# Row maxima first on the queue, a lead of eleven units, seven banks at the end, and all second-choice adds on GpSimd

## The edit

The first half's maxima of batch 0 are sent ahead of the loads of batch 1, and each of the three parts goes in one DMA for both parities instead of two. `LEAD` falls from 12 to 11, and the prologue is told in units instead of pairs, with the transpose of the first maxima after the second tile of unit 8. From unit 5 of the last batch the ring takes the three banks of `max_ps` in as well. Four chunks are transposed and copied at the end of the attention block. In the last stage GpSimd makes the sum of first and second choice for every chunk (before: for seven of sixteen), and of a chunk's four tiles ScalarE normalises three and GpSimd one (before: two each).

```diff
-LEAD = 12
+LEAD = 11
+DEEP_UNIT = 5
+SOONER = 4
-    AT = {"norm1": 2, "outT": 3, "max1": 4, "proj": 6, "q": 7, "k": 9, "norm0": 10, "max0": 12, "v": 14}
+    AT = {"norm1": 2, "outT": 3, "max1": 5, "proj": 7, "q": 8, "k": 10, "norm0": 11, "max0": 13, "v": 15}
...
+    DEEP_FROM = len(RING) * (BATCH - 1) + exp_place[GROUP * DEEP_UNIT]
+    DEEP = [(DEEP_FROM + i) % RING_BANKS for i in range(RING_BANKS)] + list(range(RING_BANKS, RING_BANKS + BANKS))
+
+    def bank_no(n):
+
+        return n % RING_BANKS if n < DEEP_FROM else DEEP[(n - DEEP_FROM) % len(DEEP)]
+
+    def bank_at(b, place):
+        no = bank_no(len(RING) * b + place)
+        return ring_ps[:, no, :] if no < RING_BANKS else max_ps[:, no - RING_BANKS, :]
...
             sp.wait_ge(mpart3, 2 * b + half + 1)
-            for parity in range(2):
-                for n in range(PARTS):
-                    row = RG * parity + TAIL + n
-                    sp.dma_start(q_tail[c][row:row + 1, half * HP:(half + 1) * HP, :],
-                                 max_part[half][HP * ST * parity:HP * ST * (parity + 1), n, :]).then_inc(mrow_in[half], 16)
+            for n in range(PARTS):
+                row = TAIL + n
+                sp.dma_start(q_tail[c][row:row + RG + 1:RG, half * HP:(half + 1) * HP, :],
+                             max_part[half][:, n, :]).then_inc(mrow_in[half], 16)
...
         sp.wait_ge(tails_set, 4)
+        rows(0, 0, 0)
         stack_load(sp, 1, 1, 0, (0, 1))
         stack_load(sp, 1, 1, 1, (0, 1))
-        rows(0, 0, 0)
...
-        for pair in range(LEAD // 2):
-            if pair == 0:
+        for m in range(LEAD):
+            if m == 0:
                 pe.wait_ge(first_in, 64)
...
-            for t in range(ST):
+            for i in range(2):
                 for slot in range(2):
-                    score_max(0, 0, pair, t, slot)
-            if pair == HP:
-                pe.wait_ge(misc_rd, PRO - 1)
-                t_max(0, 0, spare_bank)
+                    score_max(0, 0, m // 2, m % 2 * 2 + i, slot)
+                if m == 2 * HP and i == 0:
+                    pe.wait_ge(misc_rd, PRO - 1)
+                    t_max(0, 0, spare_bank)
...
+        def sooner_T(k):
+
+            pe.wait_ge(first_normed, k + 1)
+            if k >= SPARE_BANK:
+                pe.wait_ge(sooner_rd, k - SPARE_BANK + 1)
+            for t in range(ST):
+                mm = nc.tensor.transpose(ring_ps[:, k % SPARE_BANK, t * P:(t + 1) * P], z[:, k * ST + t, 0:E], ident[:, :])
+            mm.then_inc(sooner_wr, 1)
+
         pe.wait_ge(misc_rd, end)
+        sooner_T(0)
         t_norm(BATCH - 1, 1, spare_bank)
+        sooner_T(1)
         pe.wait_ge(misc_rd, end + 1)
         t_outT(1, spare_bank)
+        sooner_T(2)
         pe.wait_ge(misc_rd, end + 2)
         t_proj(spare_bank)
+        sooner_T(3)
...
+        keep_sooner(0)
         invert(end, spare_bank)
         normalise(BATCH - 1, 1, 1, spare_bank)
         first_norm(BATCH - 2)
+        keep_sooner(2)
+        keep_sooner(3)
...
-NORM_TILES = ST // 2
+NORM_TILES = ST - 1
...
-        def add_second(j):
-
-            k = ROOTS[j][0]
+        def add_second(k):
+
             pool.wait_ge(sum_load[k % RING_LOADS], 32 * (k // RING_LOADS + 1))
             nc.gpsimd.tensor_tensor(loaded(k, 0), loaded(k, 0), loaded(k, 1), ALU.add).then_inc(second_added, 1)
...
-        add_second(0)
+        for k in range(*ROOTS[0]):
+            add_second(k)
         for j, (first, end) in enumerate(ROOTS):
-            if j + 1 < PAIRED:
-                add_second(j + 1)
+            if j + 1 < len(ROOTS):
+                add_second(ROOTS[j + 1][0])
             root(j, slice(first * ST, end * ST))
+            if j + 1 < len(ROOTS):
+                add_second(ROOTS[j + 1][0] + 1)
             if j > 0:
                 for k in range(*ROOTS[j - 1]):
                     normalise(k, j - 1)
...
-        for k in range(CHUNKS):
+        for k in range(SOONER, CHUNKS):
             chunk_T(k)
...
-            if k % 2 == 0 and k < 2 * PAIRED:
-                dve.wait_ge(second_added, k // 2 + 1)
-            else:
-                dve.wait_ge(sum_load[k % RING_LOADS], 32 * (k // RING_LOADS + 1))
-                step(vec.tensor_tensor(zb, zb, loaded(k, 1), ALU.add))
+            dve.wait_ge(second_added, k + 1)
             vec.tensor_tensor(zb, zb, loaded(k, 0), ALU.add).then_inc(sums_added, 1)
```

More of the change, by code:

```diff
@@ L37, with attention @@
 UNITS = NG * ST
+DEEP_UNIT = 5
+SOONER = 4
 EPS = 1e-5
 TWO_ONES = 1.0 + 0x3F80 / 2.0 ** 23
-def attention(nc, ctx, block, x_dram, wqkv_dram, wout_dram, xT_dram, ident, ident_dram, z, moments, rstd, attn_last, w_r, early_loads, choice_rows, zero):
+def attention(nc, ctx, block, x_dram, wqkv_dram, wout_dram, xT_dram, ident, ident_dram, z, moments, rstd, attn_last, w_r, early_loads, choice_rows, zero, x1T_sooner):
     def sb(name, shape, dt):
@@ L128, in attention @@
     rstd_done = sem("rstd_done")
+    first_normed = sem("first_normed")
+    sooner_wr = sem("sooner_wr")
+    sooner_rd = sem("sooner_rd")
     x_tok = x_dram.rearrange("b (t p) e -> b p t e", p=P)
-    AT = {"norm1": 2, "outT": 3, "max1": 4, "proj": 6, "q": 7, "k": 9, "norm0": 10, "max0": 12, "v": 14}
+    AT = {"norm1": 2, "outT": 3, "max1": 5, "proj": 7, "q": 8, "k": 10, "norm0": 11, "max0": 13, "v": 15}
     STATS, AGGREGATE = AT["k"], AT["v"]
@@ L145, in maxima_for @@
         if u < H - LEAD:
-            return b, c, (u + LEAD) // 2
+            return b, c, (u + LEAD) // 2, (u + LEAD) % 2 * 2
         if b < BATCH - 1:
-            return b + 1, 1 - c, (u - (H - LEAD)) // 2
+            return b + 1, 1 - c, (u + LEAD - H) // 2, (u + LEAD - H) % 2 * 2
         return None
@@ L164, in attention @@
     task_place = {i: p for p, (kind, i) in enumerate(RING) if kind == "misc"}
+    DEEP_FROM = len(RING) * (BATCH - 1) + exp_place[GROUP * DEEP_UNIT]
[5 more added lines that the diff above has]
+        return ring_ps[:, no, :] if no < RING_BANKS else max_ps[:, no - RING_BANKS, :]
     def exp_bank(b, n):
-        return ring_ps[:, (len(RING) * b + exp_place[n]) % RING_BANKS, :]
+        return bank_at(b, exp_place[n])
     def task_bank(b, u):
-        return ring_ps[:, (len(RING) * b + task_place[u]) % RING_BANKS, :]
+        return bank_at(b, task_place[u])
+    spare_bank = ring_ps[:, SPARE_BANK, :]
     def first_bank(n):
         return ring_ps[:, (SPARE_BANK - n) % RING_BANKS, :]
-    spare_bank = ring_ps[:, SPARE_BANK, :]
     def last_in_bank(b, place):
[L179 to L183, removed]
+        n = len(RING) * b + place
+        for m in range(n - 1, max(n - 3 * len(DEEP), 0) - 1, -1):
+            of, (kind, i) = m // len(RING), RING[m % len(RING)]
+            if bank_no(m) == bank_no(n) and (kind == "exp" or has(TASK[i], of)):
                 return kind, of, i
-            place -= RING_BANKS
-        return None, 0, 0
+        return "max" if bank_no(n) >= RING_BANKS else None, 0, 0
     def before_bank(n):
@@ L400, in claim @@
                 pe.wait_ge(misc_rd, tasks_before(of, i) + 1)
+            elif kind == "max":
+                pe.wait_ge(max_done, TILES_B * BATCH)
             else:
@@ L470, in score_tail @@
             if u % (UNITS // 2) == 0 and j == 0:
-                pe.wait_ge(mrow_in[u // (UNITS // 2)], 96 * b + 96)
+                pe.wait_ge(mrow_in[u // (UNITS // 2)], 48 * b + 48)
             nc.tensor.matmul(exp_bank(b, n), k_tail[c][rows_of(j % 2), 2 * g + j // 2, t * P:(t + 1) * P],
@@ L498, in _ @@
         pe.wait_ge(load_ident, 16)
-        for pair in range(LEAD // 2):
-            if pair == 0:
+        for m in range(LEAD):
+            if m == 0:
                 pe.wait_ge(first_in, 64)
-            elif pair == SOON:
+            elif m == 2 * SOON:
                 stacks_ready(0, 0, 0)
-            elif pair == HP:
+            elif m == 2 * HP:
                 stacks_ready(0, 0, 1)
-            for t in range(ST):
+            for i in range(2):
                 for slot in range(2):
-                    score_max(0, 0, pair, t, slot)
-            if pair == HP:
-                pe.wait_ge(misc_rd, PRO - 1)
-                t_max(0, 0, spare_bank)
+                    score_max(0, 0, m // 2, m % 2 * 2 + i, slot)
+                if m == 2 * HP and i == 0:
+                    pe.wait_ge(misc_rd, PRO - 1)
+                    t_max(0, 0, spare_bank)
         def chunk(b, c, u, i, ahead):
-            t = u % 2 * 2 + i
             score_exp(b, c, u, 2 * i)
             if ahead is not None:
-                score_max(*ahead, t, 0)
+                score_max(*ahead[0:3], ahead[3] + i, 0)
             score_tail(b, c, u, 2 * i)
@@ L520, in chunk @@
             if ahead is not None:
-                score_max(*ahead, t, 1)
+                score_max(*ahead[0:3], ahead[3] + i, 1)
             score_tail(b, c, u, 2 * i + 1)
@@ L551, in body @@
                 ahead = maxima_for(b, c, u)
```

(64 more changed lines are left out.)

## The computation

```python
x = layernorm(x + attention(x, w_qkv, w_out))     # x: 16 x 512 x 128, 16 heads of 8
x = layernorm(x + ffn(x, ...))

def attention(x, w_qkv, w_out):
    q, k, v = split(x @ w_qkv)
    return (softmax(q @ k.T / sqrt(8)) @ v) @ w_out

def ffn(x, Wr, W1, b1, W2, b2, fw1, fb1, fw2, fb2):   # 8192 tokens
    scores, experts = top_2(softmax(x @ Wr))           # of 8 experts, normalised
    y_fb = gelu(x @ fw1 + fb1) @ fw2 + fb2
    for e in range(8):
        # the first 320 tokens that chose e get the expert's row, weighted and added;
        # a token that overflows takes y_fb and no later expert
        ...
    return y
```

## The kernel as it stood

| What | Value |
|---|---|
| median of 3 runs | 1004.79 us (1004.15 to 1008.35) |
| the profiled execution: time, span | 1005.38 us, 1003.3 us |
| TensorE matmul busy | 955.4 us (95%) |
| VectorE busy | 868.6 us (87%) |
| ScalarE busy | 705.0 us (70%) |
| GpSimd busy | 254.9 us (25%) |
| 20 to 60 us: granted TensorE clock | 0.50 |
| 45 to 60 us: TensorE busy, DMA share | 6.07 of 15 us, 0.90 |
| 75 to 690 us: granted TensorE clock | 1.00 |
| 980 to 1003 us: VectorE, GpSimd busy | 18.84 and 17.83 of 23 us |
| first pair of the last stage: the last statistics instructions (line 1566) | start at 955.49 us, take 0.65 us |

### One profiled run, no edit

How to read it: one execution, slowest core, us unless ns; L and a number is a source line. 1 busy time by engine, 2 the same in 40 slices (tenths; PEclk the granted TensorE clock), 3 DMA queues, 4 the chain that set the end, 5 groups by cost and what they waited for, 6 DMA issues and landing times. The chain is left out here.

```text
span 1003.3 us, 18763 instructions
## 1 busy us (share of the span) xinstructions
PE 955.4 (95%) x6840; PEld 363.7 (36%) x6840; DVE 868.6 (87%) x1905; ACT 705.0 (70%) x1390; POOL 254.9 (25%) x278
## 2 busy tenths in 40 slices
PE   3969999999999999999999999999999899999995
PEld 1112323323333323232323233232332256678764
DVE  5969999999898999999999989899999468917598
ACT  2047878788787888787878878787878765344466
POOL 4002031322313030303132231303011000066487
PEclk8579999999999999999999999999999989999998
DMA  5733536355454635353645545463501070411276
GB/s 162 208 74 118 118 118 138 122 113 153 125 138 110 150 122 118 117 118 117 138 129 106 159 123 140 112 147 118 107 24 33 2 213 2 179 42 46 89 236 201
DMA packets 105100, 119.99 MB, mean 120 GB/s; under 512 B 14320, under 2 KB 85360, under 8 KB 105008
## 3 DMA queue, kind: packets, MB, share of 16 engines
q1 hardware_dynamic: 101024, 110.51, 40.7%
q0 software_dynamic: 2480, 6.64, 2.7%
q10 hardware_dynamic: 1504, 1.64, 0.5%
HBM read 61.86 MB, written 56.10 MB: 118 GB/s over the span
## 5 line engine op out<-in xcount | busy, mean ns | idle before, releaser
L700 DVE TENSOR_REDUCE neg_max<-max_ps 128x1 f32<-128x512 f32 x1024 | 650.2, 679 | 59.8 <-PE max_ps L455 53.5
L585 ACT ACTIVATE probs<-ring_ps 128x512 f32<-128x512 f32 x1024 | 540.3, 602 | 150.3 <-PE ring_ps L473 150.1
L455 PE MATMUL max_ps<-k_main,q_main 64*128 64x512 bf16 x1024 | 379.0, 393 | 12.5 <-DMA q_main<-qk_rows 11.2
L473 PE MATMUL ring_ps<-q_tail,k_tail 64*128 64x512 bf16 x1024 | 318.1, 378 | 8.6 <-DMA q_tail<-max_part 8.6
L463 PE MATMUL ring_ps<-q_main,k_main 64*128 64x512 bf16 x1024 | 308.8, 381 | 1.7 <-ACT probs L585 1.2
L484 PE MATMUL pv_ps<-probs,v_ones 128*32 128x512 f32 x2048 | 272.8, 605 | 0.8 <-ACT probs L585 0.8
L463 PEld LDWEIGHTS ring_ps<-q_main,k_main 64*128 64x128 bf16 x1024 | 70.1, 94 | 270.9 <-ACT probs L585 223.8
L455 PEld LDWEIGHTS max_ps<-k_main,q_main 64*128 64x128 bf16 x1024 | 95.8, 94 | 134.0 <-DVE neg_max L700 80.3
L473 PEld LDWEIGHTS ring_ps<-q_tail,k_tail 64*128 64x128 bf16 x1024 | 95.1, 95 | 24.8 <-DMA q_tail<-max_part 9.2
L365 POOL TENSOR_TENSOR z_stage<-z,attn_out 128x512 f32<-128x512 f32 x15 | 19.4, 1295 | 296.9 <-issue 274.5
L484 PEld LDWEIGHTS pv_ps<-probs,v_ones 128*32 128x32 f32 x2048 | 40.3, 108 | 79.5 <-ACT probs L585 49.0
(11 more groups left out here) (188 smaller groups left out, 819.7 us busy)
## 6 DMA issues: line engine op xcount, KB each, us to landing
qk_rows<-part SPq DMA_DIRECT2D x93, 384.0 KB, 3.3
q_main<-qk_rows SPq DMA_DIRECT2D x62, 256.0 KB
k_main<-qk_rows SPq DMA_DIRECT2D x62, 256.0 KB
sum_rows<-zero_row SPq DMA_DIRECT2D x16, 512.0 KB, 3.4
x1T<-sum_rows SPq DMA_DIRECT2D x32, 256.0 KB, 3.5
x_rows<-z SPq DMA_DIRECT2D x16, 272.0 KB, 3.4
z<-in_L_attn_x SPq DMA_DIRECT2D x16, 256.0 KB, 8.5
xT<-in_xT POOLq DMA_DIRECT2D x15, 256.0 KB, 5.4
```

Source lines behind the costliest of these rows:

```text
L455: nc.tensor.matmul(max_ps[:, n % BANKS, :], q_main[c][rows, pair, t * P:(t + 1) * P], k_main[c][rows, pair, :], start=True, stop=True).the ...
L473: nc.tensor.matmul(exp_bank(b, n), k_tail[c][rows_of(j % 2), 2 * g + j // 2, t * P:(t + 1) * P], q_tail[c][rows_of(j % 2), 2 * g + j // 2, ...
L585: nc.scalar.activation(probs[u % 2][:, j, :], exp_bank(b, n), ACT.Exp, scale=SCALE).then_inc(exp_done, 1)
L700: nc.vector.tensor_reduce(neg_max[pair // HP][:, parity_of(slot), pair % HP, t:t + 1], max_ps[:, n % BANKS, :], AX.X, ALU.max, negate=True ...
```

## On the chip

New time over old: 1.0045, so close to no change.

With the change the kernel took 1009.6 us (median of 4 runs, 1009.24 to 1010.67) against 1004.47 us before: the ratio is 1.0045, with a 95% interval of 1.0026 to 1.0064.

The account below looks back on a forecast made before the run. TensorE, closely followed by VectorE, was taken to pace the attention part, and a GpSimd-VectorE loop the tail. 1004.8 - 10 - 2.5 - 1 + 9 gave about 1000 us, range 994 to 1008.

Parts of the forecast that it names:

- The start: Batch 0's first-half row maxima, sent before the next batch's loads: first tail product near 49 to 50 us, 10 us saved.
- keep their work: Attention part: its stages, paced by TensorE and closely by VectorE, have unchanged work; no loss over the batches was put down.
- four maxima that leave the start: Attention part: four row maxima fall out of the prologue and come back later for about 1 us.
- The last stage: Tail after the experts: nine fewer VectorE adds do not pay, since GpSimd's order sets the pace; net 9 us lost.
- a circle: Tail: root 2.08, GpSimd add 1.26, VectorE to next root 4.19 us; 7.6 us late pairs, 6.9 early, six rounds 43.5.
- The first pair: Tail, first pair of chunks: 0.6 us lost on top of the six rounds.
- the last pair: Tail, behind the final pair: GpSimd has five fewer tiles of 0.54 us but one more add, 1.2 us less.
- Seven banks: End of the attention part, ring enlarged in the last batch: about 1 us saved.
- The transposes moved into the attention's end: Four of sixteen chunk transposes, about 0.9 us each, go into waits of attention's last chain: 2.5 us saved after late copies.
- a case of about 1010 us: Whole kernel: late loads or half clock leave 5 us gained at the beginning, and tail rounds take 8.5 us.

## Afterwards

### Why the prediction was wrong

The measured outcome, 5 us slower, is a gain of about 10 us at the start and 3 us at the end of the attention part, against a loss of 10.1 us in the last stage and 6 us spread over the batches. The main cause is the last stage: with its old division of adds and tiles put back, and all else as changed, the kernel takes 999.5 us instead of 1009.6. The forecast had most of that loss in it, 9 us, and came to 1000 us all the same. It missed by 9.6 us, and the largest part of the miss is the 6 us in the batches, which it had put at nothing.

- **The start was right.** The forecast was a first tail product near 49 to 50 us and 10 us saved. It ran at 49.39 us instead of 60.38, and the first half of batch 0 ended 10.3 us earlier. The queue's order and the joined transfers do most of it: put alone into the kernel before, they bring the product from 60.4 to 51.9 us and the time to 995.6 us, 14 us less than the whole change. With the row maxima put first, the next batch's loads stand behind the wait for them and start 3.2 us later (47.37 instead of 44.18 us); no wait of TensorE for them shows from 45 to 110 us. The Trainium skill says ("DMA: Bandwidth & Descriptors", section "Anatomy of one DMA — SWDGE (gpsimd) path") that DMA engines do not wait on semaphores: the wait happens on the issuing sequencer. The later start of the loads agrees with that, on SyncE's queue.

- **The step that failed: the attention stages "keep their work", so fourteen batches were put at nothing, beside 1 us for four maxima that leave the start.** The work is the same, but a wait is not. A batch has 64 tiles of row maxima on three banks, counted from bank 0 anew in each batch, so the last tile of a batch and the first of the next share bank 0, and that product waits for VectorE's very last reduction. With a lead of twelve units this fell behind a unit that has transposes as a side task, and there TensorE did not wait. With eleven it falls behind a plain unit: in batch 7 VectorE ends at 391.67 us and TensorE's load waits 0.38 us for it. The first half of each batch takes 0.44 us more, 6.2 us in fourteen of them. With the banks counted on over the batches, the place of every task kept, the kernel took 1003.6 us instead of 1009.6, and the two units around the seam took 2.50 and 2.71 us instead of 2.79 and 2.89 (before: 2.50 and 2.74). The Trainium skill asks ("PSUM — Partial Sum Buffer", section "PSUM bank collisions raise a hardware error") to guard PSUM with semaphores by bank and quadrant, or simply by bank. The wait is the price of that guard where two tiles in a row use one bank; no run here was made without it.

- **The last stage: the mechanism was right, the size short by 1 to 3 us.** The forecast was a circle: GpSimd's reciprocal root of one pair of chunks, its add for the next pair's second chunk, VectorE's add and statistics, and the next root, at 7.6 us for late pairs and 6.9 for early ones, 43.5 us for six rounds against 33.9. Measured were 7.5 us for late pairs, 7.7 for the first round and 6.8 for the next two, and 43.7 us for six rounds against 33.9. The first pair lost 1.3 us instead of 0.6, and the 1.2 us expected back behind the last pair did not come: that stretch grew from 13.0 to 13.5 us. (The forecast's own terms, five tiles of 0.54 us less one add of 1.26, make 1.4 us, not 1.2.) So the stage lost 11.7 us in the traces and 10.1 us in the runs, where 9 had been put down. That it is the order and not GpSimd's load was shown by moving the second add ahead of the root: the same adds on the same engine, and the kernel took 998.4 us instead of 1009.6, six rounds 33.4 us.

- **Seven banks: the sign was right, the size was not.** 1 us was put down without a row behind it. With the three banks taken away again the kernel took 1012.7 us instead of 1009.6, so they bring 3.1 us. In the last batch's late units no maxima are computed. With four banks TensorE's weight loads stand behind ScalarE's exponentials for 11.5 of 25 us, and ScalarE in turn waits 5.1 us for products over the last 40 us of the part, against 3.3 us with seven.

- **The transposes moved into the attention's end: 2.5 us put down, nothing gained.** The forecast took TensorE's time for them as time saved. VectorE did begin to count experts 9.0 us ahead of before, where the attention part had ended 7.3 us ahead, which looks like 1.7 us from the transposes. The traces speak against it. From the attention part's last copy to the first count it is 30.7 us before and 29.0 us after, but 28.9 us in the kernel before with the queue's change alone, which has all its transposes at the old place and the full clock. The 1.7 us fit a slow stretch of the clock in the kernel before (0.50 of full speed from 804 to 810 us), behind which VectorE waited 2.10 us for the router's numbers; with the queue's change alone it waited 0.34 us there. After, VectorE works through these passes without a wait from 804.27 to 820.98 us, and TensorE, whose layers are done sooner, only stands idle for longer: 3.77 us, against 1.31 before. Before, then after:

```profile
813.26 0.29 DVE L1415 TENSOR_REDUCE r<-logits 128x16 f32<-128x128 f32 x1 [2.10 <-ACT logits L1282]
...
804.27 0.28 DVE L1460 TENSOR_REDUCE r<-logits 128x16 f32<-128x128 f32 x1
...
820.98 0.27 DVE L1481 TENSOR_TENSOR elig<-r 128x64 bf16<-128x64 f32 x1
...
821.72 0.19 PE L1197 MATMUL rank_ps<-elig,upto_less 128*128 128x64 bf16 x1 [3.77 <-DVE before L1482]
```

  Then the lead falls to 7.4 us again. This is the windows view of the kernel after (window, length, busy us and counts of TensorE, its weight loads, VectorE, ScalarE and GpSimd, granted clock, DMA share, GB/s):

```profile
803.00:822.00 19.00, 14.32 (x81) 7.24 (x74) 16.63 (x62) 11.66 (x22) 0.00 (x0) 1.00 0.83 257
822.00:827.00 5.00, 5.00 (x27) 4.46 (x27) 2.78 (x12) 2.75 (x4) 0.00 (x0) 0.66 0.00 0
```

  Just behind the idle stretch the clock was partly at the lower of its two levels, 1.2 instead of 2.4 GHz (0.66 of full speed over 5 us), while VectorE waited for TensorE's counts behind the layers' products. Eight of these took 1.63 us, against 0.89 before. All five kernels with the moved transposes show the same: TensorE idle for 3.65 to 3.83 us, the lower clock near the end of that or shortly behind it, and 50.9 to 52.0 us from the attention part's last copy to the first one-hot row, against 49.4 us with the queue's change alone. This is read from the traces. The transposes alone were not run, so what they bring or cost by themselves stays open.

The forecast's own sum was 1000.3 us. The 6.5 us that came back of the batches' loss, as the traces have it, make it 1006.8, inside the range given (994 to 1008). The rest is three smaller terms: 2.7 us more lost in the last stage (11.7 in the traces instead of 9) and 2.5 us less from the transposes, against 2 us more from the banks, together 1010.0 us for 1009.6 measured. The forecast also named a case of about 1010 us. The time fits it by chance: its conditions were a start that gives only 5 us and 8.5 us a round in the last stage, and measured were 10 and 7.5.

### What to carry to other kernels

Work that is moved to an idle engine is paid for in that engine's order: before moving it, follow who waits for it and what stands in front of it in the queue, and ask whether that in turn waits for the mover's own result. Where buffers are used in rotation, look at the seam: a count that is no multiple of the number of buffers, restarted at each round, can put two neighbours on one buffer (64 tiles on three do), and whether that costs depends on which unit the seam falls behind, so a changed lead or offset can wake it. A sum that treats a saturated steady state as unchanged should first lay one period's seam beside its neighbours, because 0.4 us in each of fourteen periods is as much as one visible stall. And time taken off an engine is saved only where the chain runs over that engine: behind the attention part it ran over VectorE, and TensorE's saved work became idle time.

### What was not expected of the hardware

The lower clock level came and went from kernel to kernel, in stretches of a few us, with small shifts of idle time. Of the profiled executions, the kernel before had 0.83 of the full clock from 800 to 820 us, the one after 0.66 from 822 to 827 us, and the one with only the queue's change had the full clock all the way from 780 to 860 us. That last one is 10.1 us shorter than before, while its attention part ended only 8.25 us earlier. The other 1.8 us was gained by its first one-hot row (840.4 against 850.5 us), after which nothing changed. A gain of 8 us upstream was thus worth 10 downstream in one kernel, and 9.0 us at the first count became 7.4 at the first one-hot row in another. The kernel before also varied more than any other here: 1003.3 to 1008.6 us in 16 executions, with a mean granted clock from 0.973 down to 0.965, where the kernel with only the queue's change took 995.0 to 996.5 us at 0.974 to 0.976.
